# Expert weights applied per token row in the first expert stage, and filler matmuls in TensorE's waits

### What is the reference?

```python
x = x + conv_attention(group_norm(x)); x = non_local_block(x)
t = to_tokens(x)
t = t + causal_attention(ln(t))
t = t + moe1(ln(t)); t = t + state_space_block(ln(t)); t = t + moe2(ln(t))

def moe1(tokens):                      # 8 experts, top 2, width 128
    combine = top2_of_softmax(tokens @ router_w.T)      # [tokens, 8]
    out = tokens
    for e in range(8):
        h = gelu(tokens @ w1[e] + b1[e])
        out = out + combine[:, e:e+1] * (h @ w2[e] + b2[e])
    return out
```

### What was edited?

- The sum of the experts is built with tokens on the partitions: the down product has the hidden values as its stationary side, 4 blocks of 128 tokens x 3 parts = 12 products of 128x128 in place of 3 of 128x512. VectorE multiplies each block by its expert weight, one scalar per partition, and adds it to a sum in SBUF (`dev`). Four products with the identity turn each tile's sum back, on top of the `b2` product. The spread products and their tile `sel` are gone.
- ScalarE applies gelu twice, to the float32 tile and to its high part; GpSimd takes the low part; VectorE adds `XN` to `XO`.
- Filler products are added: `warm_up` ahead of and within the first steps of stage1, and `idle` in experts1, in the norm ahead of the second experts, and at the end of stage5.

```diff
--- before.py
+++ after.py
...
@@ -455,13 +453,12 @@
         UNITS1 = 2 * E
         EARLY1, EARLY2 = 7, 6
-        HIGH_LAG = 6
         DOWN_LAG, WEIGH_LAG = 4, 2
+        TURNED = (7, 0)
         LAG0 = 3
         BEFORE5, BEFORE_A = 2, 4
-        HIGH_AT = 16
         MASKS_AT = 11
         FOLDS = (0, 2, 1, 3)
@@ -638,13 +635,20 @@
                                        keys[rows, b * MK:(b + 1) * MK], start=True, stop=True)
                 mm.then_inc(f_mm, 1)
+            def warm_up(n):
+
+                for m in range(n):
+                    pe.matmul(ps[:, 5, 0:2 * P].rearrange("p (m q) -> p m q", q=P), avg[:], avg[:].unsqueeze(1).broadcast_to([P, 2, P]),
+                              start=True, stop=True)
+
             def stage1():
-                wait_loaded(pe, 0)
                 def group_means(k, images, step):
                     pe.wait_ge(gst_ready, 3 * k + 1 + step)
                     if step == 0:
+                        if k == 0:
+                            wait_loaded(pe, 0)
                         wait(pe, pj0_out, PIECES * k)
                         pe.matmul(ps[:, 6, images], group4[:], gmv[:, images, 0], start=True, stop=True).then_inc(gst_mm, 1)
                     else:
@@ -755,10 +759,14 @@
                     if n in OUTWARD_AT:
                         outward(OUTWARD_AT.index(n))
+                pe.wait_ge(fill_done, 1)
+                warm_up(8)
                 for step in range(2):
                     group_means(0, FIRST, step)
+                    warm_up(2 + step)
                 for m in range(2):
                     project(0, m)
+                warm_up(2)
                 pe.wait_ge(d_const, 16 * (len(W_CONST) + 1))
                 pe.wait_ge(wmask_ready, 1)
                 pe.wait_ge(identb_ready, 1)
@@ -960,6 +968,8 @@
                         continue
                     pe.wait_ge(rstd_ready, base + i + 1)
                     spread(4 + i, rstd, i).then_inc(rb_mm, 1)
+                if one:
+                    idle(3, spare)
                 if moe:
                     for i, x in enumerate(cols):
                         pe.wait_ge(xn_done, NORM_OUT[c] + i + 1)
@@ -1044,7 +1054,7 @@
             def turn_weights(m, t):
                 for c in range(4 * t, 4 * t + 4):
-                    mm = pe.transpose(ps[0:PARTS * E, 6 + t, :].bitcast(BF16)[:, c % 4 * P:(c % 4 + 1) * P],
+                    mm = pe.transpose(ps[0:PARTS * E, 7, :].bitcast(BF16)[:, c * P:(c + 1) * P],
                                       m.wp[:, c, :, :].rearrange("p j e -> p (j e)"), identb[:])
                 mm.then_inc(wT_mm, 1)
@@ -1060,46 +1070,55 @@
                     x = m.cols[t]
                     in_parts(pe, ps[:, u % 4, :], m.w1h[:, e, :], m.w1l[:, e, :], xh[:, x], xl[:, x]).then_inc(up_mm, 1)
-                def spread(u):
-
-                    t, e = divmod(u, E)
-                    wait(pe, hw_out, u - 1)
-                    if u < 2:
-                        pe.wait_ge(wT_out, u + 1)
-                    pe.matmul(ps[:, 6 + u % 2, :], sel[:, e, :], m.wT[:, t * TT:(t + 1) * TT], start=True, stop=True).then_inc(cb_mm, 1)
-
-                def biases(t):
-
-                    if t == 0:
-                        pe.wait_ge(b2_ready, 1)
-                    for j in range(PARTS):
-                        pe.matmul(ps[:, 4 + t, :], m.b2p[:, j, :], m.wT[:, t * TT:(t + 1) * TT], start=(j == 0), stop=False)
-
                 def down(u):
+
                     t, e = divmod(u, E)
                     if t == 0 and e % 4 == 0:
                         pe.wait_ge(wl_out, e // 2 + 2)
                     pe.wait_ge(h_out, u + 1)
-                    in_parts(pe, ps[:, 4 + t, :], m.w2h[:, e, :], m.w2l[:, e, :], m.hh[:, u % 4, :], m.hl[:, u % 4, :],
-                             start=False, stop=(e == E - 1)).then_inc(dn_mm, 1)
+                    wait(pe, acc_done, u - 2)
+                    for c in range(TT // P):
+                        x = slice(c * P, (c + 1) * P)
+                        mm = in_parts(pe, ps[:, 4 + u % 3, x], m.hh[:, u % 4, x], m.hl[:, u % 4, x], m.w2h[:, e, :], m.w2l[:, e, :])
+                    mm.then_inc(dn_mm, 1)
+
+                def biases(t):
+
+                    if t == 0:
+                        pe.wait_ge(b2_ready, 1)
+                        pe.wait_ge(wT_out, m.tiles)
+                    else:
+                        pe.wait_ge(g_out, UNITS1 - 3)
+                    for j in range(PARTS):
+                        pe.matmul(ps[:, TURNED[t], :], m.b2p[:, j, :], m.wT[:, t * TT:(t + 1) * TT], start=(j == 0), stop=False)
+
+                def turn_sums(t):
+
+                    pe.wait_ge(acc_done, E * (t + 1))
+                    for c in range(TT // P):
+                        x = slice(c * P, (c + 1) * P)
+                        mm = pe.matmul(ps[:, TURNED[t], x], dev[:, t, x], ident[:], start=False, stop=(c == TT // P - 1))
+                    mm.then_inc(turn_mm, 1)
                 for u in range(EARLY1):
                     up(u)
                 pe.wait_ge(wp_ready, 1)
                 for t in range(m.tiles):
                     turn_weights(m, t)
-                spread(0)
-                spread(1)
-                biases(0)
+                idle(4, 4)
                 for u in range(UNITS1):
                     if u + EARLY1 < UNITS1:
                         up(u + EARLY1)
-                    if u + 2 < UNITS1:
-                        spread(u + 2)
-                    if u == E - 2:
+                    if u == 2:
+                        biases(0)
+                    if u == E + 2:
+                        turn_sums(0)
+                    if u == UNITS1 - 1:
                         biases(1)
                     down(u)
-                idle(12, 0)
+                idle(4, 1)
+                turn_sums(1)
+                idle(4, 1)
                 end_stage(pe, k)
             def experts2(m, k):
@@ -1271,6 +1290,7 @@
                     for r in range(2):
                         mm = pe.matmul(ps[:, 2 + 3 * n, x], wout[:, r, :], yg[:, r, x], start=(r == 0), stop=(r == 1))
                     mm.then_inc(wo_mm, 1)
+                    idle(1, 4)
                     pe.wait_ge(ysq_done, n + 1)
                     for m in range(2 * n, 2 * n + 2):
                         for r in range(2):
@@ -1315,11 +1335,15 @@
                 skips(2)
                 skips(3)
                 diagonals(2)
+                pe.wait_ge(le_out, OWN0)
+                idle(2, 3)
                 diagonals(3)
+                idle(6, 3)
                 outward(0)
                 outward(1)
                 spread_rms(0)
                 spread_rms(1)
+                idle(5, 4)
                 end_stage(pe, k)
             stage1()
@@ -1654,9 +1678,9 @@
                 if not m.first:
                     dve.tensor_tensor(m.w[:], m.ex[:], inverse, ALU.mult).then_inc(wp_ready, 1)
                     return
-                dve.tensor_tensor(m.wp[:, :, 0, :], m.ex[:], inverse, ALU.mult)
-                link(dve.tensor_tensor(m.w[:], m.ex[:], inverse, ALU.mult))
-                link(dve.tensor_tensor(m.w[:], m.w[:], m.wp[:, :, 0, :], ALU.subtract))
+                link(dve.tensor_tensor(m.ex[:], m.ex[:], inverse, ALU.mult))
+                link(dve.tensor_copy(m.wp[:, :, 0, :], m.ex[:]))
+                link(dve.tensor_tensor(m.w[:], m.ex[:], m.wp[:, :, 0, :], ALU.subtract))
                 link(dve.tensor_copy(m.wp[:, :, 1, :], m.w[:]))
                 dve.tensor_tensor(m.wp[:, :, 2, :], m.w[:], m.wp[:, :, 1, :], ALU.subtract).then_inc(wp_ready, 1)
@@ -1665,30 +1689,30 @@
                 dve.wait_ge(xh_done, NORM_OUT[1] + 2)
                 low(dve, xl[:, m.cols[1]], XN[:, m.cols[1]], xh[:, m.cols[1]]).then_inc(xl_done, 1)
-                def weigh(u):
-
-                    dve.wait_ge(g_out, u + 1)
-                    dve.wait_ge(cb_mm, u + 1)
-                    h = m.h[:, u % 8, :]
-                    dve.tensor_tensor(h, ps[:, 6 + u % 2, :], h, ALU.mult).then_inc(hw_out, 1)
-
-                def low_h(u):
-                    dve.wait_ge(hh_out, u + 1)
-                    low(dve, m.hl[:, u % 4, :], m.h[:, u % 8, :], m.hh[:, u % 4, :]).then_inc(h_out, 1)
+                def add_weighted(u):
+
+                    t, e = divmod(u, E)
+                    dve.wait_ge(dn_mm, u + 1)
+                    wait(dve, acc_done, u)
+                    for c in range(TT // P):
+                        x = slice(c * P, (c + 1) * P)
+                        part, weight = ps[:, 4 + u % 3, x], m.ex[:, 4 * t + c, e:e + 1]
+                        if e == 0:
+                            ins = dve.tensor_scalar(dev[:, t, x], part, weight, None, ALU.mult)
+                        else:
+                            ins = dve.scalar_tensor_tensor(dev[:, t, x], part, weight, dev[:, t, x], ALU.mult, ALU.add)
+                    ins.then_inc(acc_done, 1)
                 def add_experts(t):
```

(62 more changed lines are left out.)

### What does the profiler show before the change?

The page is one execution under the profiler, slowest core; times in us unless marked ns, Lnnn a source line. Parts: engine busy times, 40 slices in busy tenths (PEclk is TensorE's granted clock), DMA queues, the critical chain, the costliest instruction groups (busy, mean ns, idle before and its releaser), DMA issues.

```text
span 560.4 us, 11541 instructions; the slowest of 8 cores (551.2 to 560.4 us)
## 1 busy us (share of the span) xinstructions
PE 523.2 (93%) x4440; PEld 404.6 (72%) x4440; DVE 373.5 (67%) x701; ACT 343.4 (61%) x681; POOL 215.5 (38%) x234
## 2 busy tenths in 40 slices
PE   2889999999999888999999999999999999898897
PEld 2667887787755457788988889986654697666685
DVE  3696757656755548777786666664657489628985
ACT  2466665566556756777775666664756574328785
POOL 3354554445315562333333222234200358006933
PEclk9999999999999999999999999999979999859999
DMA  7932211212100000000000000200720000001200
GB/s 207 307 113 59 73 62 58 64 58 78 44 6 6 1 1 0 1 2 1 1 1 2 1 1 1 76 2 11 215 99 0 1 1 1 2 0 48 104 2 19
DMA packets 12430, 24.23 MB, mean 43 GB/s; under 512 B 4320, under 2 KB 5944, under 8 KB 11992
## 3 DMA queue, kind: packets, MB, share of 16 engines
q1 hardware_dynamic: 12376, 23.49, 13.8%
HBM read 22.95 MB, written 0.28 MB: 41 GB/s over the span
## 4 chain that ended last, share of the span: by engine, by line
PE 75%; DVE 12%; ACT 3%; issue 3%; PEldq 3%; POOL 2%; PEld 1%; DMA 1%; SPq 0%; POOLq 0%; DVEq 0%; ACTq 0%
PE ps L316 11%; PE ps L317 10%; PE ps L318 10%; PE ps L1002 6%; PE ps L684 5%; PE ps L707 5%; DVE moe_hl L312 4%; PE ps L719 3%; PE ps L695 3%; PEldq L441 3%; PE ps L664 1%; POOL prob L2290 1%; PE ps L671 1%; PE ps L818 1%; PE ps L681 1%
## 5 line engine op out<-in xcount | busy, mean ns | idle before, releaser
L2354 POOL TENSOR_SCALAR prob<-prob,rsum 128x128 f32<-128x128 f32 (+3 forms) x64 | 47.9, 748 | 117.4 <-DVE rsum L1593 117.4
L312 DVE TENSOR_TENSOR pTl<-ps,pTh 128x512 fp32r<-128x512 f32 (+2 forms) x96 | 50.3, 552 | 46.2 <-ACT pTh L2104 45.9
L1934 ACT ACTIVATE uT<-ps,gshift,grstd 128x1024 f32<-128x1024 f32 (+1 forms) x32 | 36.8, 1150 | 43.5 <-PE ps L707 43.4
L2272 POOL TENSOR_TENSOR prob<-prob,sum 128x512 f32<-128x512 f32 x32 | 34.3, 1072 | 69.7 <-DVE sum L1434 62.8
L2104 ACT ACTIVATE pTh<-ps 128x512 fp32r<-128x512 f32 (+2 forms) x96 | 43.6, 489 | 24.9 <-PE ps L1002 24.3
L2095 ACT ACTIVATE prob<-ps,nmax 128x128 f32<-128x128 f32 (+3 forms) x64 | 47.5, 743 | 8.3 <-DVE nmax L1587 8.2
L312 DVE TENSOR_TENSOR moe_hl<-moe_h,moe_hh 128x512 fp32r<-128x512 f32 x48 | 47.9, 1022 | 6.9 <-ACT moe_hh L2176 5.3
L1416 DVE TENSOR_REDUCE max<-ps 128x8 f32<-128x512 f32 x32 | 22.0, 689 | 40.4 <-PE ps L684 40.4
L1587 DVE TENSOR_REDUCE nmax<-ps 128x1 f32<-128x128 f32 (+3 forms) x64 | 48.0, 749 | 0.2 <-PE ps L992 0.2
L1002 PE MATMUL ps<-ident,prob 128*128 128x128 f32 x288 | 43.2, 277 | 0.9 <-POOL prob L2354 0.8
L684 PEld LDWEIGHTS ps<-k,qm 64*64 64x64 f32 x1024 | 33.1, 137 | 11.0 <-issue 11.0
(11 more groups left out here) (353 smaller groups left out, 1376.1 us busy)
## 6 DMA issues: line engine op xcount, KB each, us to landing
xwin<-in_xwin SPq DMA_DIRECT2D x32, 256.0 KB, 2.7
moe_w<-in_moe_w SPq DMA_DIRECT2D x2, 2048.0 KB, 13.5
X<-in_x SPq DMA_DIRECT2D x4, 512.0 KB, 8.5
moe_cb<-rows SPq DMA_DIRECT2D x4, 512.0 KB, 5.4
wqkvT<-in_wqkv SPq DMA_DIRECT2D x1, 1536.0 KB, 12.6
moe_w<-in_moe_w SPq DMA_DIRECT2D x2, 512.0 KB
taps<-in_taps SPq DMA_DIRECT2D x1, 928.0 KB
wmaskf<-in_wmask SPq DMA_DIRECT2D x1, 512.0 KB
```

Of the source, the lines that this page charges most:

```text
L312: return eng.tensor_tensor(dst, whole, high.bitcast(F32), ALU.subtract)
L1934: act.activation(dst.rearrange("p h s q -> p s h q"), src.rearrange("p u (m h q) -> p (u m) h q", h=H0, q=QB), ACT.Identity, bias=gshift[: ...
L2354: pool.tensor_scalar(pr, pr, rsum2[:, s % 4:s % 4 + 1], 1.0, ALU.mult, ALU.mult).then_inc(nm_done, 1)
```

### What were the times without the change?

| | before |
|---|---|
| median of 3 runs | 560.98 us |
| the profiled execution: its own time / span of its slowest core | 562.18 / 560.4 us |
| spans of cores 0 to 7 | 551.2, 553.3, 560.4, 552.9, 553.3, 558.6, 553.4, 559.3 us |
| their mean granted TensorE clock | 0.993, 0.993, 0.978, 0.993, 0.993, 0.977, 0.993, 0.978 |
| busy, slowest core (core 2) | TensorE 523.2, VectorE 373.5, ScalarE 343.4, GpSimd 215.5 us |
| chain that ended last, by engine | TensorE 75%, VectorE 12%, ScalarE 3% |
| experts1 on core 2: first up product, first spread, last `moe_hl`, end of stage | 397.0, 404.3, 434.9, about 435.8 us |
| VectorE's 128x512 passes there (`moe_h`, `moe_hl`) | 0.69 us each |
| GpSimd's 128x512 pass of two operands in stage1 | 1.07 us |

### What happened to the run time?

The edit cost 4.5% of the run time.

The changed kernel took 586.04 us (median; 585.45 to 586.32 us but for one execution) against 561.3 us for the kernel before (median of four executions, one more than in the 560.98 us above): a ratio of 1.0448, 95% interval 1.0414 to 1.0483. It is slower by about 25 us. Disturbed executions, in which some cores were slower than in the others of the same kernel, are left out of ratios and ranges: 607.05 us here, 570.48 us of the kernel before, 622.06 and 602.27 us further down, the first timing of the fillers alone, and the kernel before on the chip of the first experiments, mostly 568 to 573 us.

The account below looks back on a forecast made before the run. TensorE was taken to bound the kernel, with 75% of the chain of waits. Terms: 561 + 8 (first experts) - 2.5 (head) - 5.5 (end of stage5) = 561 us, about no change; predicted 561.0 us, range 553 to 569.

Parts of the forecast that it names:

- loss of 8 us in the first expert stage: First expert stage: +9.5 us, of which about 1.5 us comes back where the clock fell ahead of the loop.
- +9.5 us: Loop of experts1: some 8 steps at 2.85 us cost 7.5 us more; turned sums and bias product add some 2 us.
- the ring: Experts1: down product, one ScalarE pass and up product follow each other, about 0.80 + 1.33 + 0.7 = 2.85 us a step.
- a drop of the clock ahead of the loop: Ahead of the loop of experts1: the clock fell there before; about 1.5 us comes back.
- The strongest way to the slower side: End of stage5: one core of eight still loses its clock, the loss in experts1 stays unpaid, 566 us; no chance of its own.
- The short products: Down product of experts1: twelve of 128x128 at 0.11 us each, about 1.33 us against about 0.80 us before.
- Head: Start of the kernel: filler ahead of eight products brings their faster rate (1.18 us against 2.08 us) forward, about -2.5 us.
- End of the state-space stage: End of stage5: filler where TensorE is empty, -5.5 us if it holds the clock on all eight cores.

Follow-up runs that it names:

- the first timing of the fillers alone: The kernel before with only the fillers outside the first experts added (head, end of the state-space stage, last norm), on a disturbed die: 568.19 us.

### Why was the prediction wrong?

The forecast was 561 us, no change, out of a loss of 8 us in the first expert stage and gains of 2.5 us in the head and 5.5 us at the end of the state-space stage. Measured were 586.0 us against 561.3.

**The main cause of the measured outcome** is that TensorE's clock falls to 1.2 GHz in the first expert stage and stays there: for some 34 to 55 us, on 7 of 8 cores in the profiled execution. It is worth 24 us: with three unread products in each wait of that loop and nothing else changed, all cores kept 2.4 GHz and the kernel took 561.9 us in place of 586.0.

**What takes the clock is two things together.** The loop has a new wait in each step: the down product frees the buffer that ScalarE's second gelu writes, and that gelu frees the bank that the next up product needs. And the down product is now twelve of 128x128, each with its own stationary side, in place of three of 128x512. With the wait gone (six buffers in place of four) and the short products kept, the clock stayed and the kernel took 555.8 us. With the wait kept (0.70 us of ScalarE in each step of 2.44 us, TensorE busy 5.66 of 8 us) and the products long, it stayed too: 554.7 us, in a kernel made for its time alone, as it puts the expert weights on the wrong axis. Only with both did it fall. Whether the two act through one quantity that each of them lowers, such as how full the work keeps TensorE's array, or in some other way, these runs do not separate; nor do they show why one core of eight kept its clock. The Trainium skill ("TensorE: Matmul & The Clock Gate", section "Why this matters for your kernels") ties a falling clock to idle gaps of TensorE between bursts. The trace agrees only in part: the gaps here last about 0.8 us each, and gaps nearly as long between long products did not lower the clock. Once it had fallen, it came back on five cores after about 8 us in which TensorE was busy without a gap (from 439 to 447 us), but on the slowest core it did not in the 20 us from 440 to 460 us.

**The step of the prediction that failed** is "+9.5 us" for the first experts. It priced the ring (down product, ScalarE's pass and up product, each waiting for the one before it) at full clock alone. The ring itself was right and nearly so its size: a step was forecast at 2.85 us and took 3.02, most of the difference in the up product, 0.96 us behind a wait where 0.80 was forecast, and on the one core that kept its clock the stage with its norm went from 48.8 to 58.4 us, +9.6 where +8 net were forecast (the +9.5 less 1.5 for a drop of the clock ahead of the loop that the change would avoid); on the slowest core it took 81.0 us. There was no term for what a loop that stands still in every step does to the clock, though the same text priced a lost clock at the end of the state-space stage. The strongest way to the slower side was looked for in that stage, the wrong one, and at 566 us it was 20 us short. Without the fall of the clock the sum comes out: with unread products in the ring's waits the kernel took 561.9 us, and on the core that kept its clock +9.6, -3.5 and about -5.5 us stand where +8, -2.5 and -5.5 were forecast.

**The short products** were priced rightly: 0.11 us each was forecast and 0.11 us was measured, half of the rate per column of a long one (0.23 us for 512). The Trainium skill (same page, section "LDWEIGHTS (loading the stationary operand)") gives a load's time as its columns over 1.2 GHz, 0.107 us for 128. The trace agrees at full clock in the 0.11 us by which these products advance, each with a load of its own, though a load is recorded there with a duration of 0.19 us; at the lower clock they advance by 0.21 us, so the figure does not hold there.

**Head**: -2.5 us was forecast for unread products ahead of the kernel's first ones. The norm ahead of the first experts began at 384.8 us in place of 388.3 on core 5, so -3.5: eight products that took 2.08 us early in the head now take 1.18 us behind unread ones, and start 1.4 us earlier.

**End of the state-space stage**: -5.5 us was forecast, if the fillers held the clock on all cores. They did: before, three cores ran at 0.50 from 488 to 496 us and the other five at 0.79; in the changed kernel all eight keep 1.00 there. With only the fillers of head, stage end and last norm added to the kernel before, it took 552.4 us against 561.3, so -9 us for these places together where -8 was forecast; less the 3.5 us of the head, about -5.5.

**What the rewrite of the stage itself is worth** (the experts' sum with tokens on the partitions): the rest of the way is 561.9 us with the ring's wait filled by unread products, 555.8 us with the wait taken away (so the wait costs 6.1 us at full clock), 552.4 us with the stage as it was. In the profiles of the last two the stage with its norm takes the same, 50.4 and 50.3 us; the 3 us between them lie about 1 us ahead of it and 2 us behind it, and their cause was not looked into. The rewrite thus gained nothing even without its ring: it drops a spread product of 0.32 us per step, and the up product behind it advances the chain by 0.15 us less, but its short products cost 0.58 us more than long ones (a step with the wait of 3.02 us against 2.44), so that a step without a wait takes 2.03 us where it took 1.92 before the change.

### What carries over to other kernels?

Before a buffer count is kept through a rewrite, follow the free and the fill once around the loop: where the instruction just issued frees what the next one needs by way of a third engine, more buffers can end the ring (two more of each tile brought -30 us here, from 586.0 to 555.8). Price a new periodic wait of TensorE twice, at either level of its clock, above all where the change also makes the products shorter. And of a change in several places, time each alone: here two of them brought 9 us, and the third took 34.

### What did the runs show of the hardware beyond what was expected?

- Neither a wait in every step between long products (TensorE busy 5.66 of 8 us) nor a stream of short products with a weight load each (8.00 of 8.00 us) lowered the granted clock; both together did, on most cores and not on all: in the profiled execution one of eight cores ran the same instructions at 2.4 GHz throughout (5.67 of 8 us busy in the loop) and ended 15 us ahead of the next.
- How long a lowered clock stays down under 128x128 products without a gap differed from core to core: on five cores it was back after about 8 us of them, on two it stayed at 0.50 beyond 460 us (8.00 of 8.00 us busy from 448 to 456 us on the slowest), close to the end of the stage. With the clock high at the start, the same stream kept it (7.00 of 7.00 us busy at 1.00 from 430 to 437 us on the core that never lost it).
- GpSimd's subtraction of two 128x512 operands took 1.28 us here in most steps, where its pass of the same size in the first stage took 1.07 us.
